# Far one-hots of the edge-maximum passes: from a tensor against a per-partition scalar to a tensor against a tensor

## What was changed

The node numbers are kept in f16 and doubled, `[P, T, 2]` in place of `[P, T]` in f32. A far one-hot is a `tensor_tensor` with `is_equal`: its first input is the block's source numbers, its second the tile's doubled number spread over the 512 columns. Where two consecutive tiles of a step lie in neighbouring buffers of the ring (the first with an even number), one instruction makes both, 1024 columns wide; it waits for both buffers and counts both.

```diff
-            nc.gpsimd.tensor_copy(numbers[:, :], numbers_i[:, :])
+            nc.gpsimd.tensor_copy(numbers[:, :, :], numbers_i[:, :].unsqueeze(2).to_broadcast([P, T, 2]))
...
-            def far_hot(j, k):
+            def far_hot(j, k, both):
                 if k == 0:
                     dve.wait_ge(ids_loaded[j % 2], 16 * (j // 2 + 1))
-                i = T * j + k
-                if i >= HOTS:
-
-                    dve.wait_ge(hot_used, i - HOTS + 1)
-                nc.vector.tensor_scalar(hot[i % HOTS], ids[j % 2], numbers[:, k:k + 1], None, ALU.is_equal).then_inc(hot_made, 1)
+                i, many = T * j + k, 1 + both
+                if i + both >= HOTS:
+
+                    dve.wait_ge(hot_used, i + both - HOTS + 1)
+                at = BLK * (i % HOTS)
+                nc.vector.tensor_tensor(behind_parts[:, at:at + BLK * many].rearrange("p (k n a) -> p k n a", k=many, a=2),
+                                        ids[j % 2].rearrange("p (n a) -> p n a", a=2).unsqueeze(1).to_broadcast([P, many, BLK // 2, 2]),
+                                        numbers[:, k:k + many, :].unsqueeze(2).to_broadcast([P, many, BLK // 2, 2]), ALU.is_equal).then_inc(hot_made, many)
+
+            def far_hots(tiles):
+                i = 0
+                while i < len(tiles):
+                    j, k = tiles[i]
+                    both = int((T * j + k) % 2 == 0 and i + 1 < len(tiles) and tiles[i + 1][0] == j)
+                    far_hot(j, k, both)
+                    i += 1 + both
...
-                for j, k in far_tiles(m + 1):
-                    far_hot(j, k)
+                far_hots(far_tiles(m + 1))
...
-        numbers = passes.enter_context(nc.sbuf_tensor("node_numbers", [P, T], F32))
+        numbers = passes.enter_context(nc.sbuf_tensor("node_numbers", [P, T, 2], F16))
```

More of the change, by code:

```diff
@@ L1803, in max_pass @@
     WIDEST = max(STEP_WINS)
-    assert RING == QUARTER and sum(PIECES) == T and NB <= PARTS <= P
+    assert HOTS % 2 == 0 and RING == QUARTER and sum(PIECES) == T and NB <= PARTS <= P
     with stack() as ctx:
```

## The program it belongs to

```python
def _sage_pool_layer(x, src, dst, Wp, bp, Ws, Wn, b, n_nodes):
    m = jax.nn.relu(x @ Wp + bp)
    msgs = m[src]
    agg = jax.ops.segment_max(msgs, dst, num_segments=n_nodes)
    agg = jnp.where(jnp.isfinite(agg), agg, 0.0)
    return x @ Ws + agg @ Wn + b
h = _sage_pool_layer(x, src, dst, Wp1, bp1, Ws1, Wn1, b1, n)
h = _l2norm(jax.nn.relu(h))
h = _l2norm(_sage_pool_layer(h, src, dst, Wp2, bp2, Ws2, Wn2, b2, n))
```

## Baseline

| What | Value |
|---|---|
| median of 3 runs | 2707.66 us (2704.7 to 2708.98) |
| profiled execution | 2707.84 us, its span 2706.0 us |
| first indirect DMA to the start of the last, pass 1 | 683.0 to 1136.1 us |
| indirect DMAs, least / median / most | 939 / 947 / 3085 ns |
| what GpSimd waited for before them in pass 1 | issue 95.4 us, TensorE 1.8 us |
| busy in the 100 us from 880 | PE 89.47, DVE 85.37, ACT 45.98, POOL 79.28 us |
| VectorE's idle time before far one-hots, pass 1 | 49.8 us, ended by TensorE's far products |

### One profiled run, no edit

One profiled execution on the slowest core, in us unless ns is written; L12 is line 12 of the kernel. 1 busy time (PEld: TensorE's weight loads), 2 busy tenths in 40 slices (PEclk: granted clock), 3 DMA queues, 4 the chain that ended last, 5 costly groups with the idle time before them and its releaser, 6 DMA issues. The chain is left out here.

```text
span 2706.0 us, 69870 instructions
## 1 busy us (share of the span) xinstructions
PE 2391.2 (88%) x27871; PEld 1940.3 (72%) x27871; DVE 1805.7 (67%) x5324; ACT 1180.5 (44%) x2826; POOL 1172.9 (43%) x1407
## 2 busy tenths in 40 slices
PE   6777999996799889678999994687999999999999
PEld 4445777775476666545666663485999999999998
DVE  6997999997698889557988894511344444444444
ACT  5998888886354444434444443401211111111110
POOL 4003999993777777647777775300000000000000
PEclk8556999998899999789999997599999999999999
DMA  5103000003465565545656667297000000000000
GB/s 170 43 2 101 13 12 12 13 12 99 115 160 147 149 155 151 134 108 128 155 144 155 148 153 213 63 331 235 2 2 2 2 2 2 2 2 2 2 2 19
DMA packets 156202, 227.25 MB, mean 84 GB/s; under 512 B 59488, under 2 KB 121659, under 8 KB 155202
## 3 DMA queue, kind: packets, MB, share of 16 engines
q1 hardware_dynamic: 129390, 184.69, 22.9%
q0 software_dynamic: 22944, 36.72, 7.0%
q10 hardware_dynamic: 3540, 1.30, 0.2%
HBM read 122.26 MB, written 100.35 MB: 82 GB/s over the span
## 5 line engine op out<-in xcount | busy, mean ns | idle before, releaser
L1883 POOL DMA_INDIRECT max_row<-table,max_src_rows x640 | 708.9, 1108 | 260.4 <-issue 190.2
L2459 PE MATMUL prop<-g,adj 128*128 128x192 f16 x9216 | 770.0, 246 | 7.1 <-PEq L2130 7.1
L2459 PEld LDWEIGHTS prop<-g,adj 128*128 128x128 f16 x9216 | 759.1, 98 | 14.7 <-issue 12.4
L1758 POOL TENSOR_SCALAR e<-e 128x512 f32<-128x512 f32 (+1 forms) x625 | 366.1, 604 | 197.1 <-ACT e L1746 179.4
L1910 PE MATMUL max_far<-adj 128*96 128x512 f16 x1800 | 443.8, 395 | 0.0
L1772 DVE TENSOR_TENSOR e<-e,a_ps 128x1024 f32<-128x1024 f32 (+1 forms) x313 | 372.3, 1195 | 31.5 <-PE a_ps L1684 11.6
L2548 ACT ACTIVATE g<-prop_state 128x96 f16<-128x96 f32 (+1 forms) x375 | 106.0, 283 | 634.4 <-DVE prop_state L2516 634.4
L1746 ACT ACTIVATE e<-s_ps 128x512 f32<-128x512 f32 (+1 forms) x625 | 335.7, 585 | 58.8 <-PE o_ps L1696 34.7
L2018 DVE TENSOR_SCALAR adj<-adj,node_numbers 128x512 f16<-128x512 f16 x900 | 282.9, 361 | 106.9 <-PE max_far L1910 100.5
L2514 DVE SCALAR_TENSOR_TENSOR part<-prop,coef,prop_base 128x96 f32<-128x96 f32 x384 | 120.4, 314 | 312.4 <-PE prop L2459 226.1
L1910 PEld LDWEIGHTS max_far<-adj 128*96 128x96 f16 x1800 | 221.2, 130 | 144.5 <-issue 20.8
(11 more groups left out here) (280 smaller groups left out, 3380.5 us busy)
## 6 DMA issues: line engine op xcount, KB each, us to landing
weights<-max_rows_w SPq DMA_DIRECT2D x52, 400.0 KB
rows_dram<-max_out SPq DMA_DIRECT2D x100, 192.0 KB, 2.1
weights<-adj SPq DMA_DIRECT2D x48, 400.0 KB
ws_w<-weights SPq DMA_DIRECT2D x50, 384.0 KB, 5.6
max_same<-same_dram SPq DMA_DIRECT2D x196, 96.0 KB, 3.3
rows_dram<-adj SPq DMA_DIRECT2D x96, 192.0 KB
ws_w<-weights SPq DMA_DIRECT2D x50, 288.0 KB, 4.3
max_row<-table,max_src_rows POOLq DMA_INDIRECT x640
```

Of the source, the lines that this page charges most:

```text
L1758: nc.gpsimd.tensor_scalar(e_tile(u), e_tile(u), math.exp(10.0), math.exp(-10.0), ALU.min, ALU.max).then_inc(clipped, 1)
L1883: nc.gpsimd.indirect_dma_start(row[i % RING][:, j, :], None, table_dram, bass.IndirectOffsetOnAxis(ap=src_rows[:, 4 * n + j:4 * n + j + 1] ...
L2459: return nc.tensor.matmul(sums(step, t), adj[:, k, t * P:(t + 1) * P], states[:, k, :], start=start and t % 2 == 0, stop=k == END - 1 and ...
```

## Forecast, written ahead of the run

GpSimd's indirect DMAs were taken to bound both passes; far one-hot losses would go from 50 to 54 us, but with other long stretches gone about 8 us would be gained: 2700 us, range 2668 to 2728.

## Timing with the edit

New time over old: 1.0279, so slower.

The kernel became slower: 2783.53 us (median of 8 runs, 2774.54 to 2789.94) against 2707.41 us of before beside it, a ratio of 1.0279 with a 95% interval of 1.0263 to 1.0296, so 76.1 us more. The profiled execution has a span of 2784.4 us.

What follows compares the result with a forecast made beforehand.

Steps and rivals of the forecast that it cites:

- GpSimd sets the pace: Both passes: 640 indirect DMAs cost 708.9 us plus 190.2 us of issue, 899 us in all, hardly ever waiting for another engine.
- VectorE's work is nearly neutral: Far one-hots on VectorE: five take 1.40 us undisturbed, 1.56 disturbed, the new step 1.60; idle time absorbs 0.2 us.
- the 103 us: Indirect DMAs of both passes: stretches beyond 606 us at the median 947 ns; about 50 us put on far one-hots.
- A tensor-tensor operation holds a starting DMA to its own end only: DMA starts under far one-hots: each loses the mean rest of one instruction, 0.27 us, and long stretches such as 1.32 go.
- a single tensor-tensor operation: Timeline before the change: beside this 0.40 us operation a DMA took 1.20 us, 0.26 more, and would so have continued when it ended.
- the forecast 54: Expected loss in us of some 200 DMAs starting under far one-hots after the change, in place of 50.
- the forecast rule: A DMA starting under a tensor-tensor operation waits only for that operation's end, mean loss 0.27 us.
- Way to the slower side: Doubled one-hots hold DMA starts twice as long, the next following directly: 30 us more, 2738 us; chance of slower 0.29.

## Looking back

### Why the prediction was wrong

The main cause of the slowdown: tensor-tensor comparisons that follow one another on VectorE without a gap (their records overlap by some 0.08 us) seldom let one of GpSimd's indirect DMAs in between them, so a DMA that starts beside a chain of far one-hots mostly stands still until the chain is over: in one such case a DMA of 0.94 us took 2.49 us beside three comparisons of 1.61 us. The DMAs set the pace of both passes; they were busy 788.2 us instead of 708.9, which is 79.3 us beside 76.1 us of measured time. With nothing changed but a wait of VectorE for its own instruction ahead of each comparison, they were busy 690.5 us and the kernel took 2690.71 us in place of 2783.53.

Point by point, the forecast being 2700 us (2668 to 2728):

- *GpSimd sets the pace, and only its stretches count.* Right. In every run the time followed its busy time: spans against the before's 2706.0 us differed by +78.4 (the change), +135.0 (its comparisons singly), +55.2 (a memset ahead of each), -13.2 (only its ordering, with the operation of before), -16.8 (the change with waits between the comparisons) and -21.8 us (the same waits with the operation of before), its busy time by +79.3, +127.9, +57.7, -14.2, -18.4 and -18.9 us.
- *VectorE's work is nearly neutral and its idle time takes up the rest.* Right: its far one-hots went from 282.9 to 303.1 us busy, and with waits between them, at 327.6 us, the kernel was the fastest of those with the new operation.
- *Of the 103 us that the DMAs take beyond their median length, half, about 50, belong to the far one-hots: 200 DMAs that start under them, 0.25 us each.* Too much: 176 starts lost 0.18 us each, 31.9 us.
- *A tensor-tensor operation holds a starting DMA to its own end only, so the mean loss is 0.27 us.* This is the step that failed. It was read from a single tensor-tensor operation, with the scan (the running maximum) ahead of it and a tensor-scalar operation behind: there the DMA got in at its end. In a chain of tensor-tensor comparisons it fails for those that follow another VectorE instruction without a gap and have a further comparison right behind: of 85 DMAs that met such a one, 74 were held past its end, and the 85 lost 1.19 us each. The rest, which met the first comparison after idle time or the last of a chain, lost 0.26 us each, as the rule has it. Together 198 starts lost 0.66 us each, 130.3 us in place of the forecast 54. With the comparisons made singly, each of 512 columns, the loss stayed 0.66 us for 210 starts, though each instruction had become shorter; the forecast rule would have it fall.
- *Way to the slower side: an instruction of twice the length holds the DMA twice as long, and the next follows without letting it in, 30 us more, 2738 us.* The second half is the right mechanism, at too small a size; the doubled length is not the cause, since single comparisons lost as much for each start. It reckoned 0.40 us for each start; 0.66 was measured, from a base of 0.18 and not 0.25: (198 x 0.66) - (176 x 0.18) = 99 us. The other operations' losses fell by 19 us.

The Trainium skill, "SBUF — State Buffer", section "Who interferes with whom", says that a VectorE instruction with two SBUF inputs contends with a GpSimd instruction that reads SBUF, and reports that tensor-tensor operations did not stall a DMA in a probe. It infers that they take only the read side of the ports that both engines share, while making a DMA's descriptors needs the write side. The trace fits the rule on reads, though no run here tells which side the indirect DMA needs; on the probe's finding the measurement decides: beside the three comparisons the DMA lost 1.55 us.

### What to carry to other kernels

Before trading an instruction for another on VectorE, look at what GpSimd does meanwhile: where its indirect DMAs set the pace, the price of an operation is how long it holds up a DMA that starts beside it, not its own duration. That is read from the lengths of such DMAs, with what stands ahead of the operation and what follows it taken into account. A row in which a DMA gets in at the end of one operation doesn't show that it will at the end of another: look for a row with the very succession of instructions that the change will make. If the chain must stay, a wait of the engine for its own last instruction can pay: in this kernel it made a chain of three 0.34 to 0.38 us longer, and the kernel took 93 us less (2690.71 in place of 2783.53 us).

### What the runs showed of the hardware that was not expected

- Chains of tensor-scalar comparisons let a DMA in more readily than chains of tensor-tensor ones: 0.18 us lost for each start against 0.66, and 0.66 too where the tensor-tensor instructions had the same 512 columns. Of the starts that met a comparison with another right behind it, 58 of 118 lost nothing in the kernel before, and 2 of 101 after the change. In one chain of five tensor-scalar operations a DMA lost 1.32 us all the same. What decides inside the engine, the runs don't show.
- Only the start of an indirect DMA is touched. One that had 0.05 us of lead before a chain of 1.61 us still lost 1.55; but of 93 that began 0.1 to 0.9 us ahead of such operations, with VectorE idle or in a scan, none lost over 0.03 us (the trace after the change).
- A memset of one column between two comparisons, 0.06 us long, makes no gap: the next comparison still began 0.07 us before the last one's end.
- Waiting for two ring buffers at once and counting both at once, with the operation of before, took 15 us off the kernel (2695.2 us against 2710.63 beside it, ratio to before 0.9949, 0.993 to 0.9967). Its DMAs were busy 14.2 us less; why they meet fewer obstacles was not tested.
